# A decoder block on one core: new lists for all engines and new PSUM banks for all products

## The diff under test

Every call of before is still made, on the same engine, with the same arguments. What changes is the order of the calls in the lists of SyncE, GpSimd, ScalarE, VectorE and TensorE, and the bank of nearly every product. `BANKS` is new throughout (its last lines stand for it here); the orders are shown where they move most.

```diff
 BANKS = [
...
-    [("qk", 2), ("rank", 0), ("qk", 5), ("v", 2), ("scores", 1), ("scores", 3), ("att", 2), ("back", 2),
-     ("onT", 1), ("scores", 5), ("scores", 6), ("back", 7), ("onT", 7), ("down", 1), ("xsT", 5), ("down", 5),
-     ("fproj", 0), ("fproj", 3), ("fproj", 4), ("fvk", 5), ("fT", 0), ("fout", 0)],
...
+    [("rank", 0), ("v", 1), ("scores", 1), ("scores", 2), ("qk", 7), ("att", 2), ("att", 3), ("scores", 4),
+     ("scores", 6), ("scores", 7), ("wo", 7), ("xsT", 2), ("up", 2), ("down", 2), ("up", 4), ("up", 7), ("h2T", 3),
+     ("h2T", 6), ("fT", 0), ("fT", 1), ("sums", 3)],
...
+    [("scores", 0), ("v", 3), ("scores", 3), ("gate", 0), ("turn", 5), ("gate", 1), ("scores", 5), ("back", 4),
+     ("onT", 2), ("wo", 2), ("back", 7), ("xsT", 3), ("up", 6), ("fproj", 0), ("fvk", 3), ("fout", 0), ("fout", 2)],
...
 # SyncE: loads
             load_first_tile()
             load_tokens_of(0)
+            load_constants()
             load_values_weights()
-            load_constants()
+            load_rows(0)
+            load_tokens_of(1)
+            choose(0, 0)
+            choose(0, 2)
+            fetch(0, 2)
+            choose(1, 0)
+            choose(0, 1)
+            choose(1, 3)
+            load_output_weights()
             load_ffn()
-            load_tokens_of(1)
-            clear_sorted(0)
-            load_rows(1)
-            choose(0, 0)
-            clear_sorted(1)
-            load_rows(0)
...
+            load_rows(1)
+            clear_sorted(1)
+            clear_sorted(0)
...
 # ScalarE, third sublayer
             copy_gates(6)
-            square_values(1)
             copy_gates(7)
-            ready_roots()
-            copy_values(5)
             copy_values(6)
+            copy_fT(0)
             copy_values(7)
-            copy_fT(0)
             copy_fT(1)
             square_values(2)
             root_values(1)
             square_values(3)
             spread_of(2, 0)
+            square_values(4)
             spread_of(2, 1)
-            square_values(4)
+            root_values(2)
             copy_fT(2)
-            root_values(2)
...
             finish(6)
+            ready_roots()
 # VectorE, attention
...
+            mask_scores(5)
+            residual1(1)
             root_o(1)
...
+            gate_o(4)
+            mask_scores(6)
+            gate_o(5)
...
 # VectorE, third sublayer
             stats3(0)
+            head_var(3)
+            gate_values(3)
+            head_var(4)
             stats3(1)
-            head_var(3)
-            head_var(4)
-            gate_values(3)
             head_rstd(2)
...
 # TensorE, between the experts and the third sublayer
             slots_down(6)
             slots_down(7)
             transpose_h2(0)
+            transpose_h2(1)
+            project_b(0)
+            transpose_h2(2)
+            transpose_h2(3)
             project_a(0)
-            transpose_h2(1)
-            transpose_h2(2)
-            project_b(0)
-            project_b(1)
-            transpose_h2(3)
             project_a(1)
             project_a(2)
             project_a(3)
+            project_b(1)
             transpose_h2(4)
```

More of the change, by code:

```diff
@@ L109 @@
 BANKS = [
[L110 to L127, removed]
@@ L128 @@
-    [("v", 1), ("turn", 2), ("scores", 1), ("low", 1), ("scores", 3), ("v", 4), ("v", 5), ("state", 2),
-     ("scores", 5), ("scores", 6), ("v", 6), ("att", 6), ("xsT", 6), ("up", 6), ("h2T", 2), ("fvk", 2),
-     ("sums", 0), ("sums", 4), ("fT", 4)],
-    [("qk", 2), ("rank", 0), ("qk", 5), ("v", 2), ("scores", 1), ("scores", 3), ("att", 2), ("back", 2),
-     ("onT", 1), ("scores", 5), ("scores", 6), ("back", 7), ("onT", 7), ("down", 1), ("xsT", 5), ("down", 5),
-     ("fproj", 0), ("fproj", 3), ("fproj", 4), ("fvk", 5), ("fT", 0), ("fout", 0)],
+    [("qk", 4), ("v", 0), ("scores", 1), ("turn", 2), ("scores", 2), ("back", 0), ("back", 2), ("scores", 4),
+     ("onT", 0), ("wo", 0), ("att", 4), ("scores", 6), ("scores", 7), ("att", 7), ("onT", 5), ("down", 1),
+     ("xsT", 6), ("down", 5), ("h2T", 0), ("fvk", 1), ("fvk", 4), ("sums", 1), ("sums", 2)],
@@ new lines @@
+    [("qk", 0), ("scores", 1), ("scores", 2), ("qk", 6), ("turn", 4), ("state", 2), ("scores", 4), ("turn", 6),
+     ("wo", 1), ("scores", 6), ("scores", 7), ("onT", 4), ("wo", 5), ("xsT", 4), ("fproj", 2), ("fproj", 4),
+     ("fproj", 6), ("sums", 4), ("fT", 3)],
+    [("qk", 5), ("turn", 1), ("scores", 1), ("scores", 2), ("state", 3), ("scores", 4), ("v", 6), ("scores", 6),
+     ("scores", 7), ("wo", 4), ("wo", 6), ("up", 1), ("up", 3), ("xsT", 5), ("up", 5), ("fproj", 3), ("fproj", 5),
+     ("h2T", 7), ("fvk", 6), ("fout", 3)],
@@ new lines @@
+    [("rank", 0), ("v", 1), ("scores", 1), ("scores", 2), ("qk", 7), ("att", 2), ("att", 3), ("scores", 4),
+     ("scores", 6), ("scores", 7), ("wo", 7), ("xsT", 2), ("up", 2), ("down", 2), ("up", 4), ("up", 7), ("h2T", 3),
+     ("h2T", 6), ("fT", 0), ("fT", 1), ("sums", 3)],
+    [("qk", 1), ("qk", 3), ("scores", 0), ("v", 2), ("state", 1), ("turn", 3), ("scores", 3), ("gate", 0),
+     ("v", 4), ("gate", 1), ("back", 3), ("scores", 5), ("turn", 7), ("att", 6), ("back", 6), ("up", 0),
+     ("xsT", 7), ("down", 6), ("h2T", 1), ("fproj", 1), ("h2T", 4), ("fproj", 7), ("fout", 4)],
@@ new lines @@
+    [("qk", 2), ("turn", 0), ("scores", 0), ("low", 0), ("att", 0), ("att", 1), ("scores", 3), ("gate", 0),
+     ("back", 1), ("gate", 1), ("onT", 1), ("scores", 5), ("att", 5), ("onT", 3), ("wo", 3), ("onT", 6),
+     ("xsT", 0), ("down", 0), ("down", 3), ("down", 7), ("fvk", 0), ("sums", 0), ("fvk", 7), ("fT", 2), ("fT", 4)],
+    [("scores", 0), ("v", 3), ("scores", 3), ("gate", 0), ("turn", 5), ("gate", 1), ("scores", 5), ("back", 4),
+     ("onT", 2), ("wo", 2), ("back", 7), ("xsT", 3), ("up", 6), ("fproj", 0), ("fvk", 3), ("fout", 0), ("fout", 2)],
@@ L134 @@
+    [("scores", 0), ("low", 1), ("state", 0), ("scores", 3), ("gate", 0), ("gate", 1), ("v", 5), ("scores", 5),
+     ("back", 5), ("v", 7), ("onT", 7), ("xsT", 1), ("down", 4), ("h2T", 2), ("fvk", 2), ("h2T", 5), ("fvk", 5),
+     ("fout", 1)],
 ]
@@ L423, in _ @@
             load_tokens_of(0)
+            load_constants()
             load_values_weights()
-            load_constants()
-            load_ffn()
-            load_tokens_of(1)
-            clear_sorted(0)
-            load_rows(1)
-            choose(0, 0)
-            clear_sorted(1)
-            load_rows(0)
-            choose(0, 1)
-            fetch(0, 1)
+            load_rows(0)
[7 more added lines that the diff above has]
+            load_output_weights()
+            load_ffn()
             choose(0, 3)
             fetch(0, 3)
-            choose(1, 0)
-            choose(0, 2)
+            fetch(0, 1)
+            choose(1, 1)
             fetch(0, 0)
-            choose(1, 2)
-            load_output_weights()
+            load_rows(1)
+            clear_sorted(1)
+            clear_sorted(0)
             load_slots(0, 0)
@@ L444, in _ @@
             load_slots(0, 2)
+            choose(1, 2)
             load_slots(0, 3)
-            choose(1, 1)
-            fetch(0, 2)
             fetch(1, 0)
@@ L453, in _ @@
             load_slots(1, 1)
+            load_slots(1, 2)
             load_slots(1, 3)
-            load_slots(1, 2)
             store_sorted(2)
+            store_sorted(3)
             store_sorted(1)
-            store_sorted(3)
-            choose(1, 3)
             fetch(1, 3)
@@ L650, in _ @@
             turn_keys(1)
+            sine_part(6)
+            sine_part(7)
+            scale_o(0)
+            scale_o(1)
             turn_keys(2)
             turn_keys(3)
[L653 to L656, removed]
+            ln_root(0, 0)
+            ln_root(0, 1)
+            ln_shift(0, 0)
+            ln_shift(0, 1)
             scale_o(2)
             scale_o(3)
[L659 to L662, removed]
             scatter(0)
+            scatter(1)
             ln_root(0, 2)
@@ L667, in _ @@
             ln_shift(0, 3)
-            scatter(1)
             scatter(2)
@@ L679, in _ @@
             ln_root(0, 6)
+            ln_root(0, 7)
             ln_shift(0, 5)
-            ln_root(0, 7)
             ln_shift(0, 6)
@@ L693, in _ @@
             ln_root(1, 1)
+            ln_shift(1, 1)
             ln_root(1, 2)
-            ln_shift(1, 1)
             ln_shift(1, 2)
@@ L706, in _ @@
             route_weights(0)
+            ln_root(1, 5)
             turn_queries_sine(2)
             turn_queries_sine(3)
-            ln_root(1, 5)
             ln_shift(1, 5)
             ln_root(1, 6)
-            ln_shift(1, 6)
             weigh_values(1)
             ln_root(1, 7)
+            ln_shift(1, 6)
             ln_shift(1, 7)
@@ L726, in _ @@
             scale_values(3)
+            turn_queries_sine(7)
             weigh_values(5)
@@ L936, in _ @@
             silu_qk(5)
+            copy_v(0)
+            copy_v(1)
             spread_qk(1)
+            copy_v(2)
```

(289 more changed lines are left out.)

5 lines of the change are left out of this document (removed).

## The program it belongs to

```python
# 1: attention with a decay per head, 16 heads of 16, chunks of 128 tokens
q, k, v = rotate(silu(x @ Wq)), rotate(silu(x @ Wk)), x @ Wv
scores  = einsum("bthd,bshd->bhts", q, k) * D          # causal, decaying
o       = scores @ v + (q * decay_q) @ S               # S: state of the chunk before
gate    = x @ Wg1 @ Wg2
o       = group_rmsnorm(o * sigmoid(gate)) * weight
x       = layernorm(x + o @ Wo)
# 2: four experts, chosen by the token's number; their matrices are an input
e       = token_id // 3125
x       = layernorm(x + (silu(x @ C[e].T) * (x @ C[e].T)) @ C[e].T)
# 3: linear attention over the four sequences at each position (16 heads)
u       = silu(x_prev * conv[:, 0] + x * conv[:, 1])
q, k, v, g = rotate(silu(u @ Wq)), rotate(u @ Wk), u @ Wv, u @ Wg
# two routes per head, chosen by v @ router; causal products q.k, counted norms
o       = tril(q_exp @ k_exp.T * 8 ** -0.5) @ v
o       = (o - mean(o)) / sqrt(var(o) + 1e-5)           # per head
x       = layernorm(x + (silu(g) * o) @ Wout)
```

## Where the time went without the edit

| | |
|---|---|
| time, median of 3 | 156.12 us |
| profiled execution: its own time | 156.21 us |
| profiled execution: span of the trace | 154.4 us |
| PE busy | 138.6 us (90%) |
| DVE busy | 106.1 us (69%) |
| POOL busy | 90.4 us (59%) |
| ACT busy | 83.4 us (54%) |
| chain that ended last, by engine | PE 70%, POOL 9%, DVE 9%, issue 6%, ACT 3% |
| granted TensorE clock, mean | 0.998 of full speed |

### Profiler output for the unedited kernel

How to read it: one execution, slowest core, us unless ns; L and a number is a source line. 1 busy time by engine, 2 the same in 40 slices (tenths; PEclk the granted TensorE clock), 3 DMA queues, 4 the chain that set the end, 5 groups by cost and what they waited for, 6 DMA issues and landing times.

```text
span 154.4 us, 3511 instructions
## 1 busy us (share of the span) xinstructions
PE 138.6 (90%) x1164; PEld 106.4 (69%) x1164; DVE 106.1 (69%) x295; ACT 83.4 (54%) x220; POOL 90.4 (59%) x165
## 2 busy tenths in 40 slices
PE   7999999989999999689999999789995999698750
PEld 5645666676878878469998999566673678585520
DVE  0088989999998988874721144424899989999621
ACT  3032485226575955437533454789597727424891
POOL 6664399992505487337840054757688716664682
PEclk9999999999999999999999999999999999999999
DMA  5999299500000012290767856313100000000123
GB/s 129 421 366 378 84 292 314 162 11 4 0 6 2 0 38 72 83 297 29 248 234 203 273 170 162 114 68 104 34 0 0 0 2 0 4 0 0 61 78 135
DMA packets 11345, 17.67 MB, mean 114 GB/s; under 512 B 1216, under 2 KB 7872, under 8 KB 11200
## 3 DMA queue, kind: packets, MB, share of 16 engines
q1 hardware_dynamic: 10128, 14.97, 29.0%
q0 software_dynamic: 768, 2.10, 4.5%
q10 hardware_dynamic: 432, 0.39, 0.8%
HBM read 11.69 MB, written 5.77 MB: 113 GB/s over the span
## 4 chain that ended last, share of the span: by engine, by line
PE 70%; POOL 9%; DVE 9%; issue 6%; ACT 3%; POOLq 0%; DVEq 0%; ACTq 0%
PE psum L1554 18%; PE psum L1710 8%; PE psum L1571 8%; PE psum L1723 8%; PE psum L1549 6%; PE psum L1621 6%; PE psum L1637 5%; PE psum L1563 2%; PE psum L1760 2%; PE psum L1695 2%; POOL rstd L634 2%; PE psum L1651 2%; POOL rstd L521 1%; POOL slot_w L622 1%; PE psum L1642 1%
## 5 line engine op out<-in xcount | busy, mean ns | idle before, releaser
L1554 PE MATMUL psum<-wts,uT 128*128 128x400 f32 (+2 forms) x72 | 20.6, 423 | 1.5 <-ACT ys L857 1.2
L1178 DVE TENSOR_TENSOR early<-psum,con 128x1024 f32<-128x1024 f32 x16 | 18.8, 1216 | 1.2 <-PE psum L1621 1.1
L504 POOL TENSOR_TENSOR early<-early 128x256 f32<-128x256 f32 x16 | 12.9, 828 | 6.7 <-issue 2.8
L1554 PEld LDWEIGHTS psum<-wts,uT 128*128 128x128 f32 x72 | 12.4, 190 | 6.0 <-ACT ys L857 1.4
L561 POOL DMA_INDIRECT og<-ys_d,pos x8 | 8.0, 998 | 12.5 <-DMA ys_d<-ys 10.2
L796 ACT ACTIVATE h<-x,total 128x256 f32<-128x256 f32 x24 | 12.0, 501 | 4.5 <-DVE x L1210 4.5
L512 POOL TENSOR_TENSOR on<-og,ors 128x256 f32<-128x256 f32 x8 | 5.3, 681 | 15.2 <-DVE ors L1149 15.2
L1248 DVE TENSOR_TENSOR aT<-zsil,psum 128x512 f32<-128x512 f32 (+1 forms) x8 | 4.9, 620 | 12.6 <-ACT zsil L848 8.9
L1571 PE MATMUL psum<-wts,early 128*128 128x512 f32 x28 | 13.2, 600 | 0.0
L751 ACT ACTIVATE early<-psum 128x512 f32<-128x512 f32 x8 | 4.8, 598 | 11.8 <-PE psum L1571 7.3
L521 POOL TENSOR_TENSOR rstd<-rstd,con 128x1 f32<-128x1 f32 x16 | 10.0, 624 | 1.3
(11 more groups left out here) (164 smaller groups left out, 359.2 us busy)
## 6 DMA issues: line engine op xcount, KB each, us to landing
xs_d<-zeros SPq DMA_DIRECT2D x2, 896.0 KB, 8.3
slot_w<-experts SPq DMA_DIRECT2D x7, 256.0 KB, 3.7
xs<-xs_d SPq DMA_DIRECT2D x6, 256.0 KB, 3.2
ys_d<-ys SPq DMA_DIRECT2D x6, 256.0 KB, 2.6
wts<-weights SPq DMA_DIRECT2D x1, 1426.0 KB, 8.8
x_sb<-x_rows SPq DMA_DIRECT2D x2, 512.0 KB, 9.2
x_sb<-experts SPq DMA_DIRECT2D x4, 256.0 KB, 4.7
out<-x SPq DMA_DIRECT2D x8, 128.0 KB, 1.7
```

What stands on the lines that cost most here:

```text
L504: eng.tensor_tensor(dst[:, :, s, :], src[:, :, 1 - s, :], tab[:, :, s, :], ALU.mult)\
L1178: eng.tensor_tensor(probs[:, i % 2, 2 * half:2 * half + 2, :, :, :].rearrange("p g f m n -> p (g f m) n"), place("scores", i)[:, 2 * half: ...
L1554: last = eng.matmul(dst, lhsT[:, k, :], w[:, k, :], start=(k == 0), stop=(k == KT - 1))
```

## Forecast, written ahead of the run

TensorE was taken to bound the kernel until 63.3 us and VectorE to carry the load from 107 us. The sum was 156.1 - 1.2 - 0.3 - 0.7 + 0.3 - 0.3 = 153.9 us, range 150.8 to 157.2.

## Measured

Run time stayed within half a per cent, down by 0.38%.

The kernel takes 155.53 us, median of seven runs (155.24 to 156.04), against 156.12 us (156.02 to 156.44) before: 0.9962 of the time, 95% interval 0.9947 to 0.9977. It is 0.6 us faster; 2.2 us were forecast. The profiled execution took 156.04 us with a span of 154.2 us, the slowest of the seven, so its absolute times stand some tenths behind the median.

A forecast was written before the change was run, and what follows sets the result against it.

The forecast's parts named there:

- the stretch ahead of the experts: TensorE's idle time of 1.92 us at 63.3 to 69.3 us, of which 0.3 us may be won.
- opening: Start of the third sublayer: about 1.2 us from the first gate projection's wait, 0.3 us from gate projections running together.
- last chain: At the end, square, root and VectorE's variances are put ahead of other work: about 0.7 us won.
- Attention is full of TensorE's work: Until 63.3 us TensorE is busy 61.65 of 63.30 us; a new order can win nothing there, only lose.
- The first gate projection's wait of 1.20 us: At 100.78 us, for a copy of the second expert stage; another bank and work put ahead win about 1.2 us.
- 0.3 us more: After the first gate projection's wait: gate projections then run together and release VectorE sooner.
- The square-root table: Its 1.28 us load, before in an idle stretch at 127.78 us, falls to the first root; partly hidden, 0.3 us lost.
- VectorE carries the end: From 107 us VectorE carries the load; the end moves with when its work begins and with the last chain.
- A product that waits in the full first stage: Strongest way to slower: two 1.2 us waits for VectorE, full table load, no gain at 100 us: about 158 us; slower 0.25.

## Afterwards

### Why the prediction was wrong in size and right in direction

The main cause: the new order of the third sublayer wins 0.95 us (155.34 us with it alone, 0.9939 of before), and the new order of attention and experts loses 0.33 us of it again (1.0021 with that half alone). Together that is the measured 0.6 us. The forecast had 1.9 us from the third sublayer and 0.3 us from the stretch ahead of the experts. So the gain forecast for the third sublayer came out at half its size, because its opening was credited with 1.5 us on a misread wait (0.56 measured) and its last chain with 0.7 us (0.25 measured), and the 0.3 us ahead of the experts became a loss.

- *Attention is full of TensorE's work, so nothing is won there, and 0.3 us may be won in its idle 1.92 us at 63.3 to 69.3 us.* The first half of this step held: in the traces TensorE's last attention product starts at 62.84 us instead of 62.77. The second half is the step with the wrong sign. Those waits were not all empty time to be saved: the old list laid transposes of sorted slots among them, and the new list puts these behind the last output transposes. TensorE's idle time there rose to 2.23 us, and twelve transposes follow the first expert product instead of four; the third sublayer starts at 99.91 us instead of 99.17 in the traces. From the last attention product to there pass 36.39 to 36.40 us in three kernels with the transposes in their old place, and 37.06 to 37.44 us in the five profiles of kernels with the new one. With this place in TensorE's list changed alone, on the kernel with the new third sublayer, the time rose from 155.34 to 156.49 us, or by 0.98 us with each compared with the kernel before beside it. In the full change the whole half loses only 0.33 us; what makes up the difference is not shown. There the sorted tokens also come later (their loads are issued at 65.45 us instead of 63.65), and no run has the whole new order with these transposes in their old place, so whether it could have used the wait is not shown; with the old attention under the new rest the time was 156.22 us, no better.

- *The first gate projection's wait of 1.20 us disappears, and 0.3 us more.* The forecast took this for a wait for the place in PSUM, to be ended by another bank. The trace of the kernel before does not bear that out (L857 is the copy out of PSUM of the product before it in that bank, L1263 the convolution step, L872 the activation that makes the projection's input):

```profile
93.94 0.60 ACT L857 ACTIVATE ys<-psum 128x512 f32<-128x512 f32 x1 [0.86 <-PE psum L1723]
...
99.62 0.61 DVE L1263 TENSOR_SCALAR conv<-psum,wts 128x128 f32<-128x128 f32 x2 [1.89 <-PE psum L1549]
...
100.27 0.42 ACT L872 ACTIVATE uT<-conv 128x256 f32<-128x256 f32 x1 [0.48 <-DVE conv L1263]
```

 The bank was free at 94.54 us, and even ScalarE's last copy of an expert product, which the profile names as the releaser, ended at 99.79. The projection started at 100.78 us, 0.09 us after its input was made from the first tile's transpose of 99.17 us. A new bank does not shorten that chain. The wait did go from the projection, and another of 1.33 us came, for ScalarE's second normalised tile, since a transpose that needs it now stands first. The first projection starts 2.00 us after the first transpose in the kernel after (99.91 to 101.91), and 1.61 us before (99.17 to 100.78). The gate projections of chunk 0 did come earlier: with the third sublayer alone new, ScalarE takes the last of the four gates 9.44 us after the first transpose (99.28 to 108.72) instead of 11.13 (99.17 to 110.30). But VectorE still had residual sums, a convolution step and pair products ahead of the pair weights that use them, and these start only 0.45 us earlier after the first transpose. One of these sums waits in both orders for a load of tokens, and starts at 105.83 us before and 105.76 with the third sublayer alone new. In VectorE's idle time the opening is worth 0.56 us, not 1.5. A kernel with the old opening and the new remainder took 157.22 us, slower than both orders, and so settles no share.

- *The last chain is 0.7 us shorter.* It is 0.25. The last root does come 0.58 us earlier on ScalarE. But between the reciprocals of the last two roots VectorE has 3.48 us of work in both orders, and was idle for only 0.55 us of the 4.03 us before, so no more than that could be won there. The change moves two residual sums from ahead of the variances to behind them, still ahead of the reciprocal that uses this root, and VectorE becomes the last to be ready, as its timeline after shows (L1362 the variance, L1209 the sums, L1376 the operation ahead of the reciprocal, L1378 the reciprocal):

```profile
142.18 0.42 DVE L1362 TENSOR_REDUCE early<-early 128x16 f32<-128x256 f32 x1 [0.17 <-ACT early L897]
142.52 0.41 DVE L1209 SCALAR_TENSOR_TENSOR x<-psum,h 128x256 f32<-128x256 f32 x1
...
142.86 0.42 DVE L1209 SCALAR_TENSOR_TENSOR x<-psum,h 128x256 f32<-128x256 f32 x1
...
143.20 0.18 DVE L1376 TENSOR_SCALAR newton<-early 128x32 f32<-128x32 f32 x1
143.41 0.35 DVE L1378 RECIPROCAL early<-state 128x32 f32<-128x32 f32 x1
```

 Before, the reciprocal waited for the root:

```profile
143.62 0.35 DVE L1379 RECIPROCAL early<-state 128x32 f32<-128x32 f32 x1 [0.39 <-ACT state L913]
```

 Now the root has ended at 142.95 us and the reciprocal starts at 143.41.

- *The square-root table costs 0.3 us where it now falls.* It costs nothing in the trace. The load runs from 137.35 to 138.63 us, from 0.02 us after the square ahead of it and while the root's input is still being made (until 138.31 us); the root, held up by 0.34 us, ends at 138.97 us, and VectorE turns to it at 139.63. The Trainium skill, "ScalarE: Activation LUTs", section "What ACT_TABLE_LOAD costs", gives about 1,283 ns for the load and about 2.66 us for the whole switch with its drain. The first number is that of this trace (1.28 us); the second is not: the root starts 1.32 us after the end of the square.

- *VectorE carries the end, so the end moves with its idle time.* This held, and is how the gain is to be counted. With the third sublayer alone new there are 1.06 us less idle time for the same work, and 1.04 us less from the first transpose of the third sublayer to the end (52.68 to 51.64 us).

- *A product that waits in the full first stage, such as the last scores, makes the kernel slower.* The last scores did not wait, but the mechanism is there on a small scale: TensorE stands still for 0.23 us ahead of a gate product at 36.61 us, until VectorE has masked scores, and in a second profiled execution of the same kernel for 0.83 us at 37.47 us; the kernel before has no such wait. It also stands still for 0.58 us (0.98 in the second) ahead of the ranking product, which the new list puts before the fourth projection. In the first execution the last attention product came hardly later for it (62.84 us), in the second it came at 63.96 us.

### What to carry to other kernels

A wait on an in-order engine is often already paid for with other work: before counting it as idle time to be won, see which ready instructions the list puts into it, and what they cost where they go instead. On the engine that carries a stage, count idle time and not when a milestone comes: of the 1.02 us by which the second stretch became shorter here, 0.77 us was postponed work, and the third became 0.69 us longer. Before a wait is credited to a cause, look up when each thing that the instruction waited for was ready: the releaser that a profile names is inferred, and here it had ended 1 us before the wait did. And a step that makes one input earlier is worth only as much as the next-latest input allows; look at the consumer's own list first.

### What was not expected of the hardware

- The third sublayer repeats to the hundredth between two executions of the kernel after: 51.76 us in both profiles, although one reached it at 99.91 us and the other at 101.03. What varies lies in the attention: TensorE waited 0.25 us for weights in both, but for the ranking product's input 0.58 and 0.98 us, and for VectorE 0.23 us in one and 0.83 and 0.23 us in the other. Waits for weights at the start need not delay what follows: with the third sublayer alone new they were 0.36 and 0.83 us, and the last attention product still started at 62.89 us.
- ScalarE's table load does not wait for the input of the activation behind it: it started at 137.35 us, 0.02 us after the instruction ahead, while that input was ready only at 138.31 us (VectorE's sum of 0.68 us from 137.63).
